# Cross-attention with four key groups: text keys in an array of their own, an earlier split of the second run's context, and a new order of the first products

**Profile.** How to read it: one execution, slowest core, us unless ns; L and a number is a source line. 1 busy time by engine, 2 the same in 40 slices (tenths; PEclk the granted TensorE clock), 3 DMA queues, 4 the chain that set the end, 5 groups by cost and what they waited for, 6 DMA issues and landing times.

```text
span 2515.8 us, 37368 instructions
## 1 busy us (share of the span) xinstructions
PE 2475.8 (98%) x13125; PEld 1839.2 (73%) x13125; DVE 1597.5 (63%) x2961; ACT 1706.0 (68%) x3830; POOL 411.4 (16%) x567
## 2 busy tenths in 40 slices
PE   7999999999999998999999999999999999999998
PEld 7999999999999985466666666666665666666655
DVE  4131111111211247899999999999999999999983
ACT  3132212211212237999999999999999999999994
POOL 0000000000000014232122222232232231231310
PEclk9999999999999999899999999999999999999999
DMA  9473323323324266576667667676666676676761
GB/s 239 130 237 137 120 87 122 129 105 123 109 92 179 101 121 152 96 150 143 137 143 145 129 150 148 121 157 139 132 148 139 138 144 135 144 150 124 155 127 49
DMA packets 287618, 341.25 MB, mean 136 GB/s; under 512 B 89406, under 2 KB 181694, under 8 KB 287430
## 3 DMA queue, kind: packets, MB, share of 16 engines
q1 hardware_dynamic: 234032, 275.93, 49.4%
q10 hardware_dynamic: 53398, 62.93, 7.6%
HBM read 186.71 MB, written 83.89 MB: 108 GB/s over the span
## 4 chain that ended last, share of the span: by engine, by line
PE 94%; ACT 3%; DVE 1%; ACTq 1%; DMA 1%; issue 1%; SPq 0%
PE s_ps L1306 17%; PE st_ps L1279 16%; PE s_ps L427 13%; PE om_ps L461 12%; PE st_ps L447 12%; PE om_ps L479 11%; PE om_ps L502 10%; ACT s_ps L597 1%; ACT probs L589 1%; ACTq L1094 1%; PE om_ps L1326 1%; PE st_ps L1306 1%; DMA qpack<-lse_t 1%; PE s_ps L516 0%; PE st_ps L1255 0%
## 5 line engine op out<-in xcount | busy, mean ns | idle before, releaser
L597 ACT ACTIVATE s_ps<-s_ps,negmax 128x427 f32<-128x427 f32 x1280 | 761.7, 601 | 26.7 <-DVE small L661 26.7
L652 DVE TENSOR_REDUCE negmax<-s_ps 128x2 f32<-128x854 f32 x640 | 667.3, 1043 | 90.3 <-PE s_ps L427 89.7
L589 ACT ACTIVATE probs<-st_ps 128x1024 f32<-128x1024 f32 x632 | 654.3, 1035 | 45.9 <-PE st_ps L447 40.6
L427 PE MATMUL s_ps<-kpack,qpack 96*128 96x512 f32 x1280 | 433.1, 420 | 7.9 <-ACT s_ps L597 3.4
L1279 PE MATMUL st_ps<-ctx_split,w_split 128*128 128x428 f32 (+2 forms) x2280 | 430.0, 349 | 6.0 <-DVE ctx_split L1187 4.5
L1306 PE MATMUL s_ps<-w_split,ctx_split 128*128 128x320 f32 (+2 forms) x2928 | 433.7, 310 | 1.8 <-DVE w_split L1187 1.8
L1306 PEld LDWEIGHTS s_ps<-w_split,ctx_split 128*128 128x128 f32 (+2 forms) x2928 | 431.5, 187 | 2.8 <-DVE w_split L1187 2.1
L1279 PEld LDWEIGHTS st_ps<-ctx_split,w_split 128*128 128x128 f32 x2280 | 411.0, 190 | 21.8 <-DVE ctx_split L1187 4.9
L447 PE MATMUL st_ps<-qpack,kpack 104*128 104x512 f32 x1264 | 410.7, 406 | 11.9 <-ACT probs L589 10.5
L427 PEld LDWEIGHTS s_ps<-kpack,qpack 96*128 96x128 f32 x1280 | 215.3, 191 | 255.2 <-ACT s_ps L597 216.9
L395 POOL TENSOR_TENSOR small<-small,negmax 128x616 f32<-128x616 f32 x160 | 196.1, 1225 | 1160.8 <-DVE negmax L669 1160.8
(11 more groups left out here) (76 smaller groups left out, 1527.8 us busy)
## 6 DMA issues: line engine op xcount, KB each, us to landing
kpack<-kT SPq DMA_DIRECT2D x240, 256.0 KB, 5.1
qpack<-q_out SPq DMA_DIRECT2D x240, 256.0 KB, 6.1
kT<-k_out ACTq DMA_DIRECT2D x160, 217.5 KB, 2.3
ctx_split_raw<-in_ctxT SPq DMA_DIRECT2D x128, 214.0 KB, 4.4
xs_raw<-in_xT SPq DMA_DIRECT2D x85, 256.0 KB, 5.1
out<-in_xT SPq DMA_DIRECT2D x75, 256.0 KB, 5.9
out_yT<-out SPq DMA_DIRECT2D x75, 256.0 KB, 3.5
v_ip_rows<-v_out ACTq DMA_DIRECT2D x48, 320.0 KB
```

The costliest lines, as they stand in the source:

```text
L427: last = nc.tensor.matmul(s_ps[:, n % 2, z, :], qpack[r][0:ROWS_S, j, t * P:(t + 1) * P], kpack[r][0:ROWS_S, j, :], start=True, stop=True)
L589: nc.scalar.activation(probs[:, at:at + 2, :], transposed(u, duo), ACT.Exp).then_inc(p_done, 1)
L597: last = nc.scalar.activation(s_ps[:, n % 2, z, SMALL:TOK], s_ps[:, n % 2, z, SMALL:TOK], ACT.Exp, bias=negmax[:, r, IP, j, t:t + 1], accu ...
L652: nc.vector.tensor_reduce(negmax[:, r, IP, j, t0:t0 + 2], s_ps[:, n % 2, :, SMALL:TOK], AX_X, ALU.max, negate=True).then_inc(s_max, 1)
```

**Starting point.**

| | value |
|---|---|
| median of three runs | 2508.78 us (2503.11 to 2511.11) |
| profiled execution, its own time | 2517.64 us |
| its span in the trace | 2515.8 us |
| PE busy | 2475.8 us (98%) |
| DVE, ACT, POOL busy | 1597.5, 1706.0, 411.4 us |
| chain of work that ended last | PE 94%, ACT 3%, DVE 1%, rest under 1.5% each |
| PE busy in 0 to 100 us | 86.3 us |
| PE busy in 100 to 850 us | 750.0 us |
| PE busy in 1000 to 2400 us | 1394.5 us |
| `kpack<-kT` | x240, 256.0 KB each, 5.1 us to landing |
| a unit's three `kpack` issues on SP | 1.30 us |
| DMA share, 1000 to 2400 us | 0.68 |
| text key stores at 28 to 60 us (L1094) | x17, issue 0.37 to 3.74 us, landing 10.3 us |
| image key stores at 160 to 850 us (L1094) | x140, median issue 0.34 us, landing 2.3 us |

**Task.**

```python
q = _heads(hidden_states @ to_q_w)
h_txt = _sdpa(q, _heads(ehs_txt @ to_k_w), _heads(ehs_txt @ to_v_w))
h_obj = _sdpa(q, _heads(ehs_obj @ to_k_object_w), _heads(ehs_obj @ to_v_object_w))
h_oth = _sdpa(q, _heads(ehs_oth @ to_k_others_w), _heads(ehs_oth @ to_v_others_w))
h_ip = _sdpa(q, _heads(ehs_ip @ to_k_ip_w), _heads(ehs_ip @ to_v_ip_w))
out = _merge(h_txt) + _merge(h_obj) + _merge(h_oth) + _merge(h_ip)
out = out @ to_out_w + to_out_b
out = out + residual
```

**Change tried.** Three things are changed together. The text keys are stored to a new DRAM array `kT_txt` (part, channel, batch, token), in which the batches of a run lie side by side in each channel; a unit's keys are then loaded with six DMAs, three for tokens 77 to 511 from `kT` and three for tokens 0 to 76 from `kT_txt`. The split of the second run's context is attached to the first step of the list in place of the third. In the first run's keys, the high by high products of the first piece for all five blocks are issued after that piece's high parts, ahead of the wait for its low part.

```diff
--- before.py
+++ after.py
@@ -256,8 +256,10 @@
             if u >= QKR:
                 sp.wait_ge(st_done, DUOS * (u - QKR + 1))
             for n, (_, part) in enumerate(BLOCKS):
-                sp.dma_start(kpack[r][n * HD:(n + 1) * HD, :, :].bitcast(F32),
-                             d["kT"][b, part, cols, :].rearrange("(j c) t -> c j t", c=HD)).then_inc(k_packed[r], 16)
+                sp.dma_start(kpack[r][n * HD:(n + 1) * HD, :, N_TXT:TOK].bitcast(F32),
+                             d["kT"][b, part, cols, N_TXT:TOK].rearrange("(j c) t -> c j t", c=HD)).then_inc(k_packed[r], 16)
+                sp.dma_start(kpack[r][n * HD:(n + 1) * HD, :, 0:N_TXT].bitcast(F32),
+                             d["kT_txt"][part, cols, b, :].rearrange("(j c) t -> c j t", c=HD)).then_inc(k_packed[r], 16)
 
         def pack_queries(u):
             r = u % QKR
@@ -418,7 +420,7 @@
             if p == 0:
 
                 pe.wait_ge(q_packed[r], 16 * len(BLOCKS) * use(u, QKR))
-                pe.wait_ge(k_packed[r], 16 * len(BLOCKS) * use(u, QKR))
+                pe.wait_ge(k_packed[r], 32 * len(BLOCKS) * use(u, QKR))
 
             if n >= 2:
                 pe.wait_ge(s_exp, n - 1)
@@ -781,6 +783,7 @@
     att = d["attention"] = attention(nc, d)
     wq, wq_raw, xs, x_raw = att.wq, att.wq_raw, att.xs, att.x_raw
     v_ps, k_ps, t_ps = att.s_ps, att.st_ps, att.om_ps
+    d["kT_txt"] = nc.dram_tensor("kT_txt", (2, CH, BATCH, N_TXT), F32, kind="Internal").ap()
     with ExitStack() as ctx:
         def sb(name, shape, dt):
             return ctx.enter_context(nc.sbuf_tensor(name, shape, dt))
@@ -907,7 +910,7 @@
                 n += count
 
         SPLITS[ORDER[0]] = [(kind, which, n) for n in range(CC) for kind, which in (("w", "k_txt"), ("c", 0))]
-        spread("c", 1, ("k", 0, 2), (8,))
+        SPLITS[ORDER[0]] += [("c", 1, n) for n in range(CC)]
         spread("w", "v_txt", ("k", 1, 1), (2, 2, 2, 2))
         spread("c", 2, ("v", 1, 0), (2, 3, 3))
         spread("c", 3, ("k", 2, 0), (2, 2, 2, 2))
@@ -1089,7 +1092,7 @@
                         dst = d["kT"][at, part, rows, N_TXT:TOK]
                         src = k_out[:, k0 % KR, part, 0:SM + IPN - 1]
                     else:
-                        dst = d["kT"][slice(*TXT_BATCHES[run]), part, rows, 0:N_TXT].rearrange("b p t -> p b t")
+                        dst = d["kT_txt"][part, rows, slice(*TXT_BATCHES[run]), :]
                         src = k_out[:, k0 % KR, part, 0:k_cols(run)[2]].rearrange("p (b t) -> p b t", t=N_TXT)
                     nc.scalar.dma_start(dst, src.bitcast(F32)).then_inc(k_stored[k0 % KR], 16)
 
@@ -1248,13 +1251,21 @@
         def tensor_part(pe):
             def k_first():
 
+                def products(q, m, passes):
+                    for z in passes:
+                        pw, px = PASSES[z]
+                        last = nc.tensor.matmul(k_place(0, m)[:, 0:k_width(0)], w[0][:, pw, q, m * P:(m + 1) * P],
+                                                c[0][:, px, q, 0:k_width(0)], start=(q == 0 and z == 0),
+                                                stop=(q == CC - 1 and z == len(PASSES) - 1))
+                    return last
+
+                pe.wait_ge(piece_hi, NUMBER[("c", 0, 0)] + 1)
+                for m in range(QC):
+                    products(0, m, range(1))
                 for q in range(CC):
                     pe.wait_ge(piece_lo, NUMBER[("c", 0, q)] + 1)
                     for m in range(QC):
-                        for z, (pw, px) in enumerate(PASSES):
-                            last = nc.tensor.matmul(k_place(0, m)[:, 0:k_width(0)], w[0][:, pw, q, m * P:(m + 1) * P],
-                                                    c[0][:, px, q, 0:k_width(0)], start=(q == 0 and z == 0),
-                                                    stop=(q == CC - 1 and z == len(PASSES) - 1))
+                        last = products(q, m, range(0 if q > 0 else 1, len(PASSES)))
                         if q == CC - 1:
                             last.then_inc(k_acc, 1)
```

**Effect.** New time over old: 0.9982, so close to no change.

The changed kernel takes 2505.20 us (median of 22 runs, 2499.55 to 2511.23) against 2509.49 us for the kernel before (22 runs, 2502.74 to 2516.39): a ratio of 0.9982 with a 95% interval of 0.9973 to 0.9990, or 4.5 us less (2.5 to 6.8). The profiled execution took 2504.97 us (its span 2503.1 us).

The account below looks back on a forecast made before the run. TensorE, busy for 98% of the span, was taken to bound the kernel. Gains of 4.5 + 1.4 + 1.8 + 3.2 + 0.9 = 11.8 us gave 2497 us, between 2490 and 2506.

Parts of the forecast that it names:

- Keys are loaded units ahead, and SyncE is idle in most of a unit, so I count nothing for it.: Every unit: three added key loads, about 1.3 us more SyncE issue of some 19 us, and smaller packets, cost nothing.
- The second run's context is split beside the first run's products, and a wait of 4.5 us goes: Projection stage: the second run's first key block no longer waits 4.5 us for its split behind the first run's copies.
- Short stores, so that waits of 1.4 and 1.8 us go: Projection stage: long contiguous rows cut text store issues on ScalarE to about 0.4 us, removing waits of 1.4 and 1.8 us.
- A clock of 0.67 and 0.68 given back, 3.2 us: Projection stage, after both longer pauses: a third of 10.4 us at low clock, about 3.2 us, returns without the pauses.
- First products at 4.97 us in place of 5.94: Projection stage start: first high products begin when ScalarE ends the first context piece, 0.9 us earlier.
- Nothing later should take it back: After the gains: all 11.8 us lie on TensorE's path, fully busy to 850 us, so they should last.
- The way to the other side: Start of each of 80 units: query or row loads delayed 0.3 us, 24 us in all, giving 2521 us; slower: 0.07.

**Why the prediction was wrong.**

**The main cause.** The forecast was 2497 us, 11.8 us less than before; measured were 2505.2 us, 4.5 us less. The changed kernel gained 10.7 to 12.4 us in the projection stage and kept 4.5 us, as the six key loads of the first units of the attention stage (a unit is a batch and four heads, 80 in all) take the rest back. With the keys of units 0 to 2 in three loads and all others in six, the changed kernel took 2498.6 us (ratio 0.9962); with units 0 to 2 in six loads and all others in three, 2505.9 us (0.9989), as the changed kernel itself (2505.2 us, 0.9982). (Where these two kernels load in three, the text keys are left out of the computation; the bytes loaded are the same.) The median time less the start of the first score matmul in the trace, which is what is left for the attention stage, was 1606.5 to 1608.9 us in the four kernels with three loads in the first units and 1611.7 to 1615.4 us in the four with six, whatever their projection stage.

**The step that failed** is "Keys are loaded units ahead, and SyncE is idle in most of a unit, so I count nothing for it." It holds for units 3 to 79, for which it was read from a steady unit. It does not hold for unit 1: its buffers overlap the value weights, so its keys are asked for only when the last value product is done, and TensorE wants them 9 us later. There the DMAs are busy throughout (share 1.06 to 1.14), all three loads are issued 1.9 us after the first begins, all six after 3.3 us, the slowest landing takes 10.1 us and not 9.2, and the first scores wait 4.16 us, not 1.71. In four kernels with six loads there this wait was 3.5, 3.7, 4.1 and 4.2 us; in four with three loads it was 1.7 us each time.

**The wait is a third of it; the rest is in part the clock, and that part is not pinned down.** Between the two kernels that differ in which units have six loads, 7.3 us were measured, and the wait of unit 1 is 2.4 of them. After the longer pause the granted clock was 0.66 for 5 us, and matmuls ran partly at 1.2 GHz in place of 2.4 GHz; with three loads in units 0 to 2 it was 1.00 at the same point. From the first scores of the stage to the sixth pair of score matmuls of unit 1 it took 42.3 us in the changed kernel and 38.5 us where units 0 to 2 had three loads: 3.8 us, so 1.4 beside the wait. But the short pause of 1.7 us is no guard: in one of four traces with it, that of the kernel before, the clock was 0.89 and then 0.77 there, while behind the pauses of 3.5 to 4.2 us it was low in all four.

Over launches, the mean granted clock was 0.9950 with units 0 to 2 in three loads (5 launches) and 0.9933 with them in six (11), which on 2,500 us is an estimated 4.3 us, give or take 4 by the spread of the launches; with the wait of 2.4 us it makes 6.7 us, beside the 7.3 us measured. The kernel before had 0.9943 and 0.9941 (23 and 21 launches) and the changed kernel 0.9943 (22), though it no longer has the two low stretches of the projection stage, worth some 3 us; by these means, what was given back there was lost again later. No run shows which later stretch of low clock belongs to the wait.

The Trainium skill (TensorE: Matmul & The Clock Gate, Part 1: The HAM clock gate) says that activity releases the throttle and that the same kernel differs from run to run in how many matmuls run cold. The traces agree: with TensorE busy throughout from 100 to 850 us the clock was 1.00, and 44 launches of the kernel before ranged from 0.990 to 0.997 in mean clock and from 2502.3 to 2516.0 us.

**The other steps**, point by point:

- The second run's context is split beside the first run's products, and a wait of 4.5 us goes: right in the changed kernel. By itself, without the short stores, it was worth less: with only the early split and the new order of products the wait for key copies grew from 1.4 to 5.9 us, first scores came 2.9 to 4.6 us earlier, and the kernel took 2507.3 us (ratio 0.9997).
- Short stores, so that waits of 1.4 and 1.8 us go: right. A pair of stores now takes 0.81 to 2.22 us to issue, where the longest pair took 4.79, and the median landing in that stretch fell from 10.3 to 4.4 us. The issue of 0.4 us each that was expected came in six of ten pairs; the other four took up to 1.2 us each. The Trainium skill (DMA: Bandwidth & Descriptors, Specifications) gives 512 B as the least transfer for line rate; by that rule rows of 308 B were slow and rows of 1,540 B are not, and the trace agrees.
- A clock of 0.67 and 0.68 given back, 3.2 us: right in the trace, where both stretches are at 1.00. By the two rows it is 3.4 us (5.1 us at 0.67 and 5.3 us at 0.68), not 3.2.
- First products at 4.97 us in place of 5.94: they started at 4.91. The difference is 1.0 us, not 0.9; with both slips mended the sum is 12.1 us in place of 11.8, which changes nothing here.
- "Nothing later should take it back" was true up to 850 us only: TensorE's path is full to there, and the sum stopped where the next pause begins.
- The way to the other side was a delay of the query or row loads by the extra issues and packets, 0.3 us in each of 80 units. Something near it happened, with the wrong load and the wrong count: the keys themselves came late, 2.4 us in one unit, plus the clock. Its 24 us did not come: in the 77 later units nothing could be measured.

**What stays open.** Whether the number of the loads or their short rows of 308 B make the keys late was not separated: every six had three of them. With only the early split and the new order of products, and no more loads, 2.9 to 4.6 us were gained in the traces and 0.8 us measured (interval 4.0 less to 2.5 more). The 4.6 isn't explained by this cause; the 2.9 lies within the spread of the runs. The six loads in the kernel before cost 2.8 us (0.5 to 5.0) and in the changed kernel about 7; the intervals overlap, and whether the difference is real wasn't settled.

**What to carry to other kernels.**

A gain on a path that is full holds only up to the next place where that engine pauses, so go on to that place before summing. A load issued "units ahead" in the steady state may be issued just in time for the first units, where buffers are handed over from another stage: price an added load there first. And a pause costs more than its length where TensorE's clock falls behind it (0.66 for 5 us here), while a pause removed may bring back more than its length.

**What was not expected of the hardware.**

- Nine more DMAs for three units cost about 7 us. 231 more in the other 77 units cost nothing that can be measured (2498.59 us with them and 2498.58 without, in 5 and 6 launches, ratios 0.9962 and 0.9951), at a DMA share of 0.70 against 0.69.
- Splitting each load of 256 KB into 217.5 and 38.5 KB made the set of three land later where the DMAs were full, with the same bytes: the last landing came 12.6 and 12.9 us after the first issue in two kernels with six loads, and 10.5 and 10.6 us in two with three.
- Two stores of 308 B rows held ScalarE for as long as 6.92 us, when they came while earlier ones were still on the way; pairs of the same size with 1,540 B rows took at most 2.22 us.
